# Two transformer layers on eight cores: the exponential of attention split into one instruction for each half of the queries, and four instead of two buffers for one weight stream

**Trace summary.** How to read it: one execution, slowest core, us unless ns; L and a number is a source line. 1 busy time by engine, 2 the same in 40 slices (tenths; PEclk the granted TensorE clock), 3 DMA queues, 4 the chain that set the end, 5 groups by cost and what they waited for, 6 DMA issues and landing times.

```text
span 7695.1 us, 62210 instructions; the slowest of 8 cores (7651.3 to 7695.1 us)
## 1 busy us (share of the span) xinstructions
PE 5224.3 (68%) x23328; PEld 2332.5 (30%) x23468; DVE 1826.1 (24%) x2707; ACT 2100.9 (27%) x3175; POOL 227.5 (3%) x433
## 2 busy tenths in 40 slices
PE   2887767776456657776767766597667776635777
PEld 0541111111242225544454443361111111212323
DVE  4731121111524421121211212422121112330101
ACT  1254434443120001101011011245334443223432
POOL 0000000000000010000000000000000000000000
PEclk6975555555658888888888888695555555668988
DMA  1110000000002337747477472010000000001223
GB/s 46 23 23 0 0 0 0 0 0 0 0 12 52 58 55 133 129 81 127 79 127 129 74 130 45 12 23 11 0 0 0 0 0 0 0 13 26 52 34 95
DMA packets 59570, 306.51 MB, mean 40 GB/s; under 512 B 7536, under 2 KB 7936, under 8 KB 29456
## 3 DMA queue, kind: packets, MB, share of 16 engines
q0 software_dynamic: 57952, 285.67, 21.3%
q1 hardware_dynamic: 1328, 16.84, 0.6%
HBM read 579.65 MB, written 8.39 MB: 76 GB/s over the span
## 4 chain that ended last, share of the span: by engine, by line
PE 49%; ACT 19%; DVE 13%; DMA 11%; issue 6%; DVEq 1%; ACTq 0%; POOL 0%; POOLq 0%; PEldq 0%
ACT arena L680 13%; PE ps L669 12%; DVE ps L724 5%; PE ps L541 4%; PE ps L1329 4%; DMA arena<-wu_s 4%; DMA arena<-wd_s 4%; PE ps L1128 3%; PE ps L1261 3%; PE ps L1188 2%; PE ps L1191 2%; PE ps L1392 2%; PE ps L1222 2%; PE ps L521 1%; DMA arena<-wsd_s 1%
## 5 line engine op out<-in xcount | busy, mean ns | idle before, releaser
L680 ACT ACTIVATE arena<-ps,mnegc 128x2048 bf16<-128x2048 f32 x512 | 1007.1, 1967 | 1092.1 <-PE ps L669 1092.1
L669 PE MATMUL ps<-arena 64*128 64x512 bf16 x2048 | 947.8, 612 | 180.2 <-ACT arena L680 171.0
L694 PE MATMUL ps<-arena 128*65 128x512 bf16 x2048 | 979.4, 632 | 11.6 <-ACT arena L680 11.6
L724 DVE RECIPROCAL ps<-ps 1x1024 f32<-1x1024 f32 x64 | 419.8, 6560 | 2074.3 <-ACT arena L680 1952.8
L1188 PE MATMUL ps<-arena 128*128 128x256 bf16 x2048 | 502.8, 291 | 198.3 <-DMA arena<-wu_s 183.5
L1191 PE MATMUL ps<-arena 128*128 128x256 bf16 x2048 | 501.7, 291 | 0.0
L732 PE MATMUL ps<-arena,one 1*64 1x512 bf16 x128 | 65.7, 614 | 641.2 <-ACT arena L727 641.2
L694 PEld LDWEIGHTS ps<-arena 128*65 128x65 bf16 x2048 | 278.2, 161 | 693.9 <-issue 693.9
L669 PEld LDWEIGHTS ps<-arena 64*128 64x128 bf16 x2048 | 212.4, 122 | 900.4 <-issue 897.4
L1329 PE MATMUL ps<-arena 128*128 128x512 bf16 x1001 | 314.9, 475 | 180.3 <-ACT arena L1318 177.1
L541 PE MATMUL ps<-wbuf,arena 128*128 128x256 bf16 x3072 | 404.1, 275 | 47.7 <-DMA rows<-bqkv 47.5
(11 more groups left out here) (175 smaller groups left out, 4847.0 us busy)
## 6 DMA issues: line engine op xcount, KB each, us to landing
arena<-wg_s POOLq DMA_DIRECT2D x64, 1024.0 KB, 11.6
arena<-wu_s POOLq DMA_DIRECT2D x64, 1024.0 KB, 16.7
arena<-wd_s POOLq DMA_DIRECT2D x64, 1024.0 KB, 9.6
arena<-wsd_s POOLq DMA_DIRECT2D x64, 256.0 KB, 4.0
wbuf<-w_s POOLq DMA_DIRECT2D x64, 256.0 KB, 3.7
arena<-w_s POOLq DMA_DIRECT2D x16, 1024.0 KB, 8.3
arena<-wsg_s POOLq DMA_DIRECT2D x8, 1024.0 KB, 8.9
arena<-wsu_s POOLq DMA_DIRECT2D x8, 1024.0 KB, 13.3
```

The lines of the kernel that those rows point to most:

```text
L669: qh=qh: e.matmul(pss[:, half * 512:(half + 1) * 512], kt[off:off + 64, ts(kc)], qt[off:off + 64, qh * 1024 + half * 512:qh * 1024 + (half ...
L680: etok = b.emit("scalar", lambda e, pe=pe: e.activation(s.p_t2[pe][:], self.PS[0:128, 0:2048], AF.Exp, bias=s.mneg_col[:]), inc=s.SS)
L694: pvb=pvb: e.matmul(self.PS[0:DH + 1, pvb + half * 512:pvb + (half + 1) * 512], s.v_tm[kc][:, h * (DH + 1):(h + 1) * (DH + 1)], s.p_t[pi][ ...
L724: trc = b.emit("vector", lambda e, pvb=pvb: e.reciprocal(self.PS[0:1, 1024:2048], self.PS[DH:DH + 1, pvb:pvb + 1024]), inc=s.VS)
```

**Old kernel.**

| | before |
|---|---|
| median of 2 runs | 7717.69 us (7708.82 to 7726.56) |
| the profiled execution | 7696.64 us |
| its span on the slowest core | 7695.1 us |
| TensorE matmul busy (PE) | 5224.3 us, 68% |
| ScalarE busy (ACT) | 2100.9 us, 27% |
| VectorE busy (DVE) | 1826.1 us, 24% |
| exponentials, ACT, 128x2048, 512 of them | 1007.1 us, 1967 ns each |
| score matmuls, PE, 2048 of them | 947.8 us, 612 ns each |
| value matmuls, PE, 2048 of them | 979.4 us, 632 ns each |
| reciprocals, DVE, 1x1024, 64 of them | 419.8 us, 6560 ns each |

**Task.**

```python
x = x + attn0(layernorm(x), ...)     # 16 heads of 64, rotary positions
x = x + ffn0(layernorm(x), ...)      # 16 routed experts and a shared branch
x = x + attn1(layernorm(x), ...)
x = x + ffn1(layernorm(x), ...)      # binarized weights

# attention, both layers
attn = softmax(einsum('bhqd,bhkd->bhqk', q, k) * scale, axis=-1)
out  = einsum('bhqk,bhkd->bhqd', attn, v)

# shared branch of ffn0
gs = einsum('bsd,fd->bsf', h, Ws_g)
us = einsum('bsd,fd->bsf', h, Ws_u)
shared = einsum('bsf,df->bsd', gelu(gs) * us, Ws_d)
```

**Modification.** In attention the exponential over 128x2048 becomes two over 128x1024, one for each half of the queries, each issued right behind the score matmuls of its half and with a semaphore value of its own. The probability buffers are the same four of 128x1024, numbered by half and then by chunk. In the shared branch the slices `wsd_s` rotate through four buffers with four semaphores instead of two; the two new buffers lie where `sel_fm` is written later.

```diff
-            s.SD = [b.semaphore("SD0"), b.semaphore("SD1")]
+            s.SD = [b.semaphore("SD0"), b.semaphore("SD1"),
+                    b.semaphore("SD2"), b.semaphore("SD3")]
...
-        s.p_t2 = [s.av(4 * 1024 + i * 4096, 128, 2048) for i in range(2)]
...
-            return tokS
-
-        def emit_exp(kc):
-            pe = kc % 2
-            b.wait("scalar", self.pt_guard.get(2 * pe))
-            b.wait("scalar", self.pt_guard.get(2 * pe + 1))
-            etok = b.emit("scalar", lambda e, pe=pe: e.activation(
-                s.p_t2[pe][:], self.PS[0:128, 0:2048], AF.Exp,
-                bias=s.mneg_col[:]), inc=s.SS)
-            self.stb_guard[0] = self.stb_guard[1] = etok
-            etoks[0][pe] = etoks[1][pe] = etok
+            pi = qh * 2 + kc % 2
+            b.wait("scalar", tokS)
+            b.wait("scalar", self.pt_guard.get(pi))
+            etok = b.emit("scalar", lambda e, pss=pss, pi=pi: e.activation(
+                s.p_t[pi][:], pss, AF.Exp, bias=s.mneg_col[:]), inc=s.SS)
+            self.stb_guard[qh] = etok
+            etoks[qh][kc % 2] = etok
...
-            pi = 2 * (kc % 2) + qh
+            pi = qh * 2 + kc % 2
...
         for kc in range(TC):
             emit_st(0, kc)
-            tokS = emit_st(1, kc)
-            b.wait("scalar", tokS)
-            emit_exp(kc)
+            emit_st(1, kc)
...
-        wsd_b = [s.av(M_WSD + i * 2048, 128, 1024) for i in range(2)]
+        wsd_b = [s.av(M_WSD, 128, 1024), s.av(M_WSD + 2048, 128, 1024),
+                 s.av(M_SCFM, 128, 1024), s.av(M_SCFM + 2048, 128, 1024)]
...
-                    wq = wsd_b[fs % 2]
-                    b.wait("gpsimd", self._wsd_g.get(fs % 2))
+                    wq = wsd_b[fs % 4]
+                    b.wait("gpsimd", self._wsd_g.get(fs % 4))
                     wt = b.emit("gpsimd", lambda e, fs=fs, wq=wq: e.dma_start(
-                        out=wq[:], in_=dram["wsd_s"][fs]), inc=s.SD[fs % 2], by=16)
+                        out=wq[:], in_=dram["wsd_s"][fs]), inc=s.SD[fs % 4], by=16)
...
-                    self._wsd_g[fs % 2] = dn_tok[DC - 1]
+                    self._wsd_g[fs % 4] = dn_tok[DC - 1]
```

**Outcome.** Faster: a run takes 3.8% less time than it did.

The change makes the kernel faster. Over 10 runs of before and 11 of after the medians are 7714.49 and 7429.67 us; the ratio is 0.9617, 95% interval 0.9584 to 0.9649, about 295 us less. A ratio in this document leaves out executions in which the cores of one die had a lower granted clock than the others and were over 1% longer (two of the 11 of after), and of such an execution only a core of the other die is read. The profiled execution took 7382.09 us against 7696.64 us.

What follows compares the result with a forecast made beforehand. The prediction took attention to be bound by the TensorE and ScalarE ring, and after the change by TensorE's own matmuls at its low clock. Savings of 240, 40 and 70 us sum to 350 us, so 7365 us, between 7130 and 7480 us.

Steps and rivals of the forecast that it cites:

- TensorE's 0.36 us of idle time in a chunk goes away: Attention chunk loop: TensorE's 0.36 us wait for the exponential's end disappears, and nothing on ScalarE ends last.
- The first half's PSUM is free early: Attention: with two exponentials, the first half's PSUM is free long before TensorE has done the previous chunk's values.
- A chunk takes 3.55 us: Attention chunk loop: TensorE's matmuls set 3.55 us a chunk, 0.5 us less in each of 480 chunks, 240 us.
- About 1.2 us at each head's end, 40 us: Attention, head ends: the gap closes and the next head's first exponentials end earlier, about 1.2 us in 32 heads, 40 us.
- About 70 us from the weight buffers: Shared branch's down projection: a slice every 2.1 us, by DMA rate, instead of 3.3 us; 64 slices save about 70 us.
- The clock stays at about 0.5: Attention: TensorE keeps its granted clock of 0.52, near 1.2 GHz; the forecast time holds this.
- a rise: Attention: TensorE rises to 2.4 GHz, ScalarE's 2.2 us a chunk is the limit, about 6850 us; chance one in six.
- the other two terms: The 40 us at the heads' ends in attention and the 70 us from the down projection's weight buffers.
- The strongest way to no gain: Attention: waits at the two more semaphores of a chunk replace the 0.36 us gap; the time ends at about 7700 us.
- The sum of 350 us: Whole kernel: 240 us from the chunks, 40 us from the heads' ends and 70 us from the weight buffers.

**Why the prediction was right, and where it missed.**

The main cause of the result: in attention, TensorE no longer waits for ScalarE. Before, the scores of a chunk and its exponential took turns, and only the value matmuls ran beside the exponential: scores 1.96 us, exponential 1.97 us, 0.14 us until the next scores, 4.07 us in all, while the matmuls of a chunk take only 3.66 us. With the exponential in two halves this ring is shorter than the matmuls and TensorE has no idle time inside a head; a chunk takes 3.66 us. That is 0.41 us in each of 480 chunks, 197 us. With the ends of the heads, the stretches that hold the two attentions became 112.0 and 111.6 us shorter, 224 of the 315 us between the traces. The other 82 us came from the down projection of the shared branch, with four buffers for its weight slices. With the exponential split and the two weight buffers of before, the whole kernel stood at 0.9688 of the time before.

- *TensorE's 0.36 us of idle time in a chunk goes away, and with it the exponential leaves the path.* Right. The exponential's line had 13% of the chain of work that ended last and is not among the lines listed after, and TensorE was busy for 52 of 52 us inside a head.
- *The first half's PSUM is free early, and this frees TensorE.* True, and enough by itself, but not needed. With both halves released only by the second exponential a chunk still took 3.67 us, since the first exponential starts 0.83 us earlier (1.13 instead of 1.96 us after the scores) and both are done 0.42 us before they are needed. With the early start taken away instead and the separate release left, it was 3.66 us too. Only with both taken away did it rise to 4.22 us and the kernel to 7668.86 us. The prediction named one of two remedies, and the change brings both.
- *A chunk takes 3.55 us, 1.79 us for the scores and about the same for the values, 240 us in all.* This is the term that was mis-sized. It was 3.66 us: 1.82 us from scores to values and 1.84 to 1.85 us from values to scores, where the prediction took 1.76 us for the way back without a row for it. The trace before had a bound: with its 0.36 us of idle time taken off, its chunk of 4.07 us leaves 3.71 us for TensorE, not 3.55 us. The gain was 197 us of the 240 us foreseen; 0.11 us in 480 chunks is 53 us, of which rounding 0.52 us down to 0.5 us had taken off 10.
- *About 1.2 us at each head's end, 40 us.* Too much by a third. From first to last reciprocal, attention 0 became 104.0 us shorter on core 4 (1313.2 to 1209.2 us). This is a stretch of 15 heads, 6.93 us each, of which 15 chunks give 6.15 us and the rest, put down to the head's end, 0.8 us, about 25 us for 32 heads. No run takes this part by itself.
- *About 70 us from the weight buffers, by 1.2 us less for each of 64 slices.* It was 82 us between the traces, and 84 us on core 0 with four buffers as the only change (394 to 310 us). The size is near, but the limit was another: the prediction held DMA to allow one slice in 2.1 us, from the rate of one large load, and with four loads in flight more than half of the issues came 1.73 us apart, TensorE's own pace. At 1.73 us for each of the 64 slices the same sum would have given 100 us; the others came later.
- *The clock stays at about 0.5; a rise was given one chance in six.* It stayed at 0.50. The 6850 us given for a rise don't follow from the 2.2 us a chunk named with them: 1.87 us less in 480 chunks and the 110 us of the other two terms would be near 6710 us.
- *The strongest way to no gain: waits at the two more semaphores of a chunk.* They cost nothing that can be seen. Every kernel with the exponential split has them, and a chunk took 3.66 or 3.67 us wherever the ring was short enough.

The sum of 350 us becomes 197 + 25 + 82 = 304 us with the sizes measured. The gain was 315 us between the two traces on core 4, 272.7 us on core 0, the difference being mostly scatter in the routed experts, and 295 us by the ratio. The forecast of 7365 us was 65 us below the median of 7429.67 us, inside the range: two terms were too large by 43 and 15 us and the third too small by 12 us, so a little of the error cancelled by luck.

**What to carry to other kernels.**

Where two engines work in turns on one buffer, add up the ring (work of one, work of the other, the hand-overs) and compare it with the work that the busier engine has in the same period. Shortening the ring helps until it falls below that work, and no further: beyond this the time is set by that engine, here 3.66 us, and an instruction more (0.15 us of ScalarE) is free. While the ring is the longer one, the same instruction costs its 0.15 us in every chunk, as when the two halves started late and were released together (4.22 us against 4.07 us). To learn which part of such a change does the work, take the parts away one at a time and then together; two remedies for one wait hide each other.

**What the runs showed of the hardware that was not expected.**

TensorE kept the lower of its two clock levels through 52 us without any idle time (clock 0.50 in the window 632 to 684 us after), with score matmuls that use 64 rows and value matmuls that write 65 columns. Matmuls of 512 columns started 0.43 us apart there and 0.216 us apart in the shared branch, where matmuls are 128 by 128 and the clock was 0.89 over the stretch after, 0.91 before, and 1.00 in the window looked at. The page "TensorE: Matmul & The Clock Gate" of the Trainium skill, section "What's actually happening", says that the throttle is the default and that activity releases it; here full-time activity of this kind did not, and the measurement decides. Whether the small shapes are the reason was not tried and stays open. At 2.4 GHz the eight matmuls of a chunk would take about 1.73 us by the distances of the shared branch, less than ScalarE's 2.12 us; this is an estimate, as no run reached that level in attention.

The exponential of 128x1024 took 1111 ns and that of 128x2048 1967 ns, so an instruction of this kind carries about 0.26 us that doesn't depend on its width (2 x 1111 - 1967 = 255 ns, an estimate that takes the rest to grow with the width). Two of them back to back, however, took 2.12 us, only 0.15 us more than the single one, so that about 0.1 us of the second overlaps with the first (2 x 1.11 - 2.12 us).
